# A convolution-attention network: the order of four stages changed, and its projections made in f16

**Profile.** One profiled execution on the slowest core, in us unless ns is written; L12 is line 12 of the kernel. 1 busy time (PEld: TensorE's weight loads), 2 busy tenths in 40 slices (PEclk: granted clock), 3 DMA queues, 4 the chain that ended last, 5 costly groups with the idle time before them and its releaser, 6 DMA issues. The chain is left out here.

```text
span 5210.4 us, 96578 instructions
## 1 busy us (share of the span) xinstructions
PE 4343.3 (83%) x33952; PEld 2542.1 (49%) x33952; DVE 3113.3 (60%) x5236; ACT 2376.8 (46%) x3652; POOL 458.8 (9%) x396
## 2 busy tenths in 40 slices
PE   6554888989755699999999999999995877772995
PEld 3333666656444344444444444455552434332994
DVE  3212665644365677777777777777772566665333
ACT  1012444432232255555555555555553555553662
POOL 0001000000000000000000000000002344421331
PEclk9787999999877699999999999999997988886997
DMA  2333443435523301111020202020003222213436
GB/s 92 109 80 78 92 91 86 92 109 166 162 81 95 89 29 50 40 37 47 37 54 36 54 29 59 32 55 36 30 28 92 78 64 86 68 37 109 134 91 182
DMA packets 289739, 392.92 MB, mean 75 GB/s; under 512 B 84307, under 2 KB 264335, under 8 KB 280495
## 3 DMA queue, kind: packets, MB, share of 16 engines
q1 hardware_dynamic: 265570, 292.19, 21.5%
q10 hardware_dynamic: 12016, 67.13, 3.1%
q0 software_dynamic: 11776, 28.14, 1.6%
HBM read 193.43 MB, written 193.84 MB: 74 GB/s over the span
## 5 line engine op out<-in xcount | busy, mean ns | idle before, releaser
L1423 DVE TENSOR_REDUCE kpart<-kmps 128x1 f32<-128x448 f32 x2744 | 1580.7, 621 | 253.2 <-PE kmps L1331 246.6
L1393 ACT ACTIVATE kprob<-kscore 128x896 f32<-128x896 f32 x1400 | 1278.2, 917 | 946.8 <-PE kscore L1347 946.8
L1357 PE MATMUL kacc<-kprob,kvs 128*64 128x448 f32 x5600 | 1306.1, 543 | 10.0 <-ACT kprob L1393 10.0
L1331 PE MATMUL kmps<-kks,kqs 96*64 96x448 f16 x5488 | 927.8, 359 | 27.3 <-DMA kvs<-scratch_gv 25.6
L1347 PE MATMUL kscore<-kqs,kks 97*64 97x448 f16 x5600 | 775.7, 354 | 12.4 <-DMA kqs<-kmt 6.6
L1331 PEld LDWEIGHTS kmps<-kks,kqs 96*64 96x64 f16 x5488 | 323.6, 109 | 499.7 <-DVE kpart L1423 207.9
L1347 PEld LDWEIGHTS kscore<-kqs,kks 97*64 97x64 f16 x5600 | 328.9, 110 | 450.1 <-issue 319.6
L1357 PEld LDWEIGHTS kacc<-kprob,kvs 128*64 128x64 f32 x5600 | 385.2, 137 | 236.0 <-ACT kprob L1393 103.3
L561 PE MATMUL hscore<-hnaug,hcaug 128*112 128x280 f32 x896 | 253.5, 427 | 126.9 <-DMA hnaug<-in_onehot_dram 108.3
L494 ACT COPY hprobT<-htps 100x448 f32<-100x448 f32 x224 | 108.7, 535 | 320.9 <-PE htps L576 320.9
L561 PEld LDWEIGHTS hscore<-hnaug,hcaug 128*112 128x112 f32 x896 | 155.5, 184 | 192.7 <-DMA hnaug<-in_onehot_dram 108.5
(11 more groups left out here) (260 smaller groups left out, 5192.5 us busy)
## 6 DMA issues: line engine op xcount, KB each, us to landing
scratch_xrows<-kfill ACTq DMA_DIRECT2D x56, 1040.0 KB, 4.0
ext<-scratch_xrows SPq DMA_DIRECT2D x56, 260.0 KB, 3.1
hcaug<-scratch_caug SPq DMA_DIRECT2D x28, 462.0 KB
cy<-scratch_yrows SPq DMA_DIRECT2D x28, 448.0 KB, 12.9
hnaug<-scratch_nmap SPq DMA_DIRECT2D x28, 434.0 KB
hvwin<-scratch_vmap SPq DMA_DIRECT2D x112, 100.0 KB
kqs<-scratch_gq SPq DMA_DIRECT2D x48, 196.0 KB, 6.0
kks<-scratch_gk SPq DMA_DIRECT2D x24, 392.0 KB, 7.5
```

What stands on the lines that cost most here:

```text
L1331: last = nc.tensor.matmul(mps[h * QT:(h + 1) * QT, m % NMB, 0:CHUNK], qs[target][0:SPLIT, chunk, h, j * QT:(j + 1) * QT], ks[target][0:SPL ...
L1357: ins = nc.tensor.matmul(acc[at:at + 2 * HD, 0:CHUNK], vs[s][:, kt, h, :, :].rearrange("p a d -> p (a d)"), prob[:, kt % NPB, h, :], start ...
L1393: nc.scalar.activation(prob[:, kt % NPB, :, :], score[:, kt % 2, :, 0:CHUNK], ACT.Exp, scale=float(HD) ** -0.5).then_inc(expd, 1)
L1423: nc.vector.tensor_reduce(part[:, j, kc:kc + 1], mps[:, m % NMB, 0:CHUNK], AX.X, ALU.max).then_inc(reduced, 1)
```

**Starting point.**

| what | value |
|---|---|
| median of 3 runs | 5207.48 us (5202.05 to 5210.22) |
| profiled execution | 5212.05 us, span 5210.4 us |
| TensorE matmul busy | 4343.3 us, 83% of the span |
| VectorE busy | 3113.3 us, 60% |
| ScalarE busy | 2376.8 us, 46% |
| GpSimd busy | 458.8 us, 9% |
| mean granted TensorE clock | 0.912 |

**Task.**

```python
# x: (2, 256, 56, 56), so 2 * 3136 = 6272 tokens of 256 channels
h = groupnorm(x)                                  # 32 groups, statistics over a whole image
k, q, v = (einsum('bchw,ndc->bndhw', h, W) for W in (Wk, Wq, Wv))
x = x + window_attention(k, q, v, rel_h, rel_w)   # 8 heads, a 7x7 window around each pixel, softmax
t = tokens(x)                                     # (2, 3136, 256)
n = layernorm(t)
g = global_mha(n, g_in_w, g_out_w)                # 8 heads over all 3136 tokens of an image
l = local_mha(n, t_in_w, t_out_w)                 # 4 heads, a window of 5 tokens
f = silu(concat(g, l) @ fus_w1.T + b) @ fus_w2.T + b
y = layernorm(n + f)
y = layernorm(y + silu(y @ ffn_w1.T + b) @ ffn_w2.T + b)
t = t + y
z = layernorm(t)
p = softmax(z @ gate_w + gate_b)                  # 8 experts, the two largest are kept
t = t + sum_over_2(p_e * (gelu(z @ W1[e] + b1[e]) @ W2[e] + b2[e]))
```

**Change tried.** Conv maps: the weights for the relative positions are built after the first image's normalisation, the padded image is zeroed by GpSimd, the second image's statistics are taken between evictions of the first image's value maps, and it is normalised between the first evictions of the row terms. The three parts of the augmented map are stored as soon as each is evicted. The block ends without waiting for those stores; the conv attention waits for them ahead of the second image's strips. Its one-hot rows are loaded from the ScalarE queue, its memsets are shared by GpSimd and VectorE, and TensorE waits for the rows of the first strip buffer alone.

Token projections: weights (times 64) and tokens are split into f16 high and low parts, and each f32 product becomes three f16 products; ScalarE writes an f32 copy of q and k, from which VectorE takes the low part.

Token block: the lists become functions called in an order. On TensorE the gate logits and `var2` move from the end of a step to behind the next step's first fusion product. On VectorE the probabilities go ahead of the first `lo1` and the centring ahead of the second.

Experts: the table is loaded first, weights are split one expert at a time between the first tiles, and every expert gets at least one tile, so that tile n never needs an expert beyond n. The second bias goes through DRAM on 128 partitions.

```diff
 # conv maps, VectorE
+                for n in range(IMGS * NG):
...
+                        evacuate(1, n).then_inc(ev[1], 1)
+                        if b + 1 < IMGS:
+                            slot = (i - NCH * CT) // 2
+                            if 0 <= slot < CPI:
+                                part_stats(b + 1, 2 * slot)
+                                last = part_stats(b + 1, 2 * slot + 1)
+                                if slot == CPI - 1:
+                                    aggregate(last)
...
+                            if i == c_end + 1:
+                                normalise(b + 1, 0)
+                            if i == c_end + 5:
+                                normalise(b + 1, 1)
 # conv maps, stores
-                    wait_all_evacuated(sp, (b + 1) * NG)
+                    wait_all_evacuated(sp, b * NG + c_end)
...
+                            sp.dma_start(aug(g, h, slice(0, HD)), flat(cmap[h * HD:(h + 1) * HD, g, :, :, :, :])).then_inc(c_stored, 16)
...
+                        wait_all_evacuated(sp, b * NG + c_end + SROWS * (g + 1))
...
+                        wait_all_evacuated(sp, b * NG + w_start + WW // XG * (g + 1))
...
-                sp.wait_ge(stored, IMGS * stored_img)
 # conv attention
+                sp.dma_start(ident[:, :], io["ident"]).then_inc(ld_w, 16)
+                load_strip(0)
                 for m in range(NV):
                     load_values(m)
+                load_strip(1)
...
-                t.wait_ge(ld_w, 16 * (1 + 2 * HEADS))
+                t.wait_ge(ld_w, 16)
...
+                        ge(t, (ld_h[half], 16 * HEADS))
...
+                            a.dma_start(naug[x][g][HD:AUG, h, :, :].rearrange("p a b -> p (a b)"), io["onehot"]).then_inc(ld_h[x], 16)
 # token projections, TensorE and ScalarE
-                                last = nc.tensor.matmul(bank[:, 0:CHUNK], wt[:, k, w * C + m * P:w * C + (m + 1) * P], xl[:, half, k, :],
-                                                        start=k == 0, stop=k == CT - 1)
+                                for n, (p, q) in enumerate(SPLITS):
+                                    last = nc.tensor.matmul(bank[:, 0:CHUNK], w16[:, src, p, k, w * C + m * P:w * C + (m + 1) * P], x16[:, half, q, k, :],
+                                                            start=k == 0 and n == 0, stop=k == CT - 1 and n == 2)
...
+                            nc.scalar.activation(wide[:, j % 2, :], src, ACT.Identity, bias=bg[:, 2 * w + m:2 * w + m + 1], scale=1.0 / WSCALE)
...
-                        evacuate(c, half, range(half_g, NG))
+                        evacuate(c, half, range(half_g, 7))
+                        if more:
+                            high(c + 1, 1 - half)
+                        evacuate(c, half, range(7, NG))
 # token block, TensorE and VectorE
+                    fusion_up(a, 0)
+                    gate_logits(d)
+                    variance("var2", c, after("ysq2", c, 1))
+                    for m in range(1, FT):
+                        fusion_up(a, m)
+                    token_mean(c)
...
+                    probabilities(d)
+                    hidden_low(0, a, 0)
+                    token_centre(c)
+                    hidden_low(0, a, 1)
+                    top_two(d)
 # experts
-                t.wait_ge(w_lo, 2 * EXPERTS)
...
+                    if n < EXPERTS:
+                        t.wait_ge(w_lo, 2 * (n + 1))
...
                 for n in range(NST):
+                    if n + 1 < EXPERTS:
+                        high_weights(n + 1)
```

More of the change, by code:

```diff
@@ L177, in conv_maps @@
         ps = ctx.enter_context(nc.psum_tensor("gps", [P, 8, 512], F32))
-        loaded_img, loaded_w = sem("g_loaded_img"), sem("g_loaded_w")
+        loaded_img, loaded_w = [sem(f"g_loaded_img{k}") for k in range(CT)], sem("g_loaded_w")
+        cleared = sem("g_cleared")
         zeroed = sem("g_zeroed")
@@ L266, in wait_staging @@
             if b and i in (c_start, c_start + 1):
-                eng.wait_ge(stored, b * stored_img)
+                eng.wait_ge(c_stored, b * stored_img)
+            if b and i in (c_end, c_end + 1):
+                eng.wait_ge(r_stored, b * stored_img)
+            if b and i == w_start:
+                eng.wait_ge(w_stored, b * stored_img)
         with nc.Block() as block:
@@ L282, in _ @@
                 for b in range(IMGS):
[L283 to L286, removed]
+                    if b + 1 < IMGS:
+                        sp.wait_ge(normed, (b + 1) * CT)
+                        load_image(b + 1)
                     for s in range(NCH):
@@ L309, in _ @@
                     sp.wait_ge(half, 16 * IMGS * NVG // 2)
+            @block.gpsimd
+            def _(g):
+                nc.gpsimd.memset(xpad[:, :, :, :], 0.0).then_inc(cleared, 1)
+                nc.gpsimd.memset(bdwide[:, :, :, :, :], 0.0).then_inc(cleared, 1)
             @block.vector
@@ L318, in link, with part_stats, aggregate @@
                     v.wait_ge(step, done[0])
[L320 to L347, removed]
+                def part_stats(b, j):
+                    k, s = divmod(j, CPI)
+                    v.wait_ge(loaded_img[k], 16 * (b + 1))
+                    return nc.vector.bn_stats(stats[:, k, s, :], img[:, k, s * CHUNK:(s + 1) * CHUNK])
+                def aggregate(last):
                     link(last)
@@ L358, in _, with inverse, normalise @@
                     link(nc.vector.tensor_scalar(var[:, :], var[:, :], EPS_GN, None, ALU.add))
+                def inverse(b):
                     v.wait_ge(std_done, b + 1)
                     link(nc.vector.reciprocal(rstd[:, :], var[:, :]))
+                def normalise(b, k):
                     if b:
[L362 to L371, removed]
+                        v.wait_ge(grp, (b - 1) * NG + c_end)
+                    nc.vector.tensor_scalar(xpad[:, k, PADW:PADW + HH, PADW:PADW + WW],
+                                            img[:, k, :].rearrange("p (a b) -> p a b", b=WW),
+                                            gstat[:, k, 0:1], rstd[:, k:k + 1], ALU.subtract, ALU.mult).then_inc(normed, 1)
@@ new lines, in _ @@
+                nc.vector.memset(relh[:, :, :], 0.0).then_inc(zeroed, 1)
+                nc.vector.memset(relw[:, :, :], 0.0).then_inc(zeroed, 1)
+                nc.vector.memset(bdh[:, :, :, :, :], 0.0)
+                for j in range(CT * CPI):
+                    last = part_stats(0, j)
+                aggregate(last)
+                deviation(0)
+                variance(0)
+                inverse(0)
+                v.wait_ge(cleared, 1)
+                for k in range(CT):
+                    normalise(0, k)
@@ L373, in _, with root @@
             @block.scalar
             def _(a):
-                for b in range(IMGS):
-                    a.wait_ge(step, STEPS_PRE + b * STEPS_IMG + 7)
+                def root(b):
+                    a.wait_ge(step, STEPS_A[b] + 7)
                     nc.scalar.activation(var[:, :], var[:, :], ACT.Sqrt).then_inc(std_done, 1)
[L378 to L382, removed]
+                root(0)
@@ L384, in _, with group_mean @@
+                for n in range(IMGS * NG):
+                    b, i = divmod(n, NG)
+                    if evac_engine(n) == 0:
+                        a.wait_ge(grp, n + 1)
+                        wait_staging(a, b, i)
+                        evacuate(0, n).then_inc(ev[0], 1)
+                        if b + 1 < IMGS and i == c_start + 6:
+                            root(b + 1)
             @block.tensor
             def _(t):
-                t.wait_ge(loaded_w, 16 * (7 + 2 * HPG))
-                for b in range(IMGS):
-                    t.wait_ge(step, STEPS_PRE + b * STEPS_IMG + 2)
+                def group_mean(b):
+                    t.wait_ge(step, STEPS_A[b] + 2)
@@ L393, in _ @@
+                group_mean(0)
+                group_deviation(0)
+                for b in range(IMGS):
                     t.wait_ge(normed, (b + 1) * CT)
@@ L396, in _ @@
                         kind, s, m = groups[i]
+                        if b + 1 < IMGS and i == c_start:
+                            group_mean(b + 1)
+                        if b + 1 < IMGS and i == c_start + 4:
+                            group_deviation(b + 1)
                         if n >= NB:
@@ L464, in conv_attention @@
         ld_w = sem("h_ld_w")
+        ld_h = [sem(f"h_ld_h{x}") for x in range(2)]
         ld_s = [sem(f"h_ld_s{x}") for x in range(2)]
@@ L467, in conv_attention @@
         ld_r = [sem(f"h_ld_r{x}") for x in range(2)]
-        ones_set, padded = sem("h_ones_set"), sem("h_padded")
+        ones_set = sem("h_ones_set")
+        padded = [[sem(f"h_padded{x}{g}") for g in range(NHG)] for x in range(2)]
         s_done = sem("h_s_done")
@@ L544, in _ @@
                             sp.wait_ge(s_done, 2 * STEPS * (u + 1))
+                            if u + 2 == STRIPS:
+                                for part in (c_stored, r_stored, w_stored):
```

(138 more changed lines are left out.)

481 lines of the change are left out of this document (280 added, 201 removed), and 9 rows, old and new, of the table ORDER.

**Estimate beforehand.** No single resource was taken to bound the kernel: four stages run one after another, so savings add. Terms of 118, 59, 42 and 25 us sum to 244 us, giving 4965 us, range 4910 to 5045.

**Outcome.** Faster: a run takes 5.5% less time than it did.

The kernel takes 4922.61 us (median of 4 runs, 4910.52 to 4930.69) against 5208.85 us before (4 runs): a ratio of 0.9449, 95% interval 0.9425 to 0.9473. The profiled execution took 4918.25 us, its span 4916.5 us, the mean granted TensorE clock 0.932 (0.912 before).

The account below looks back on a forecast made before the run.

Parts of the forecast that it names:

- 118: Conv maps and start of the conv attention: predicted sum in us of 38, 73 and 7 removed.
- the experts' term: Experts: TensorE's 36.5 us wait for all weights shrinks to the first expert's; splits load ScalarE; 25 us net saved.
- Token block: predicted 42 us: Token block: centring and probabilities moved ahead, a fusion product filling TensorE's wait; 3 us in each of 14 steps.
- a fusion product fills TensorE's wait for the variance: Token block, TensorE: claimed as part of the 3 us saved in each of 14 steps.
- Conv maps: predicted 45 us: Conv maps: about 38 us saved between the images, 7 us by weights and zeroing off the first image's start.
- the second image's statistics go under the first image's products: Conv maps: second image's statistics and normalisation done during the first image; about 38 us go.
- The idle time taken, 46 us: Conv maps, between the images: TensorE taken as idle for 15.9 us and then 30 us.
- The cost of normalising between evictions: Conv maps: normalising the second image between evictions costs perhaps 7 us, leaving about 38 us saved.
- Start of the conv attention: predicted 73 us: Before the conv attention: earlier stores, split memsets, two load queues, eight awaited one-hot loads cut TensorE's 108.3 us wait.
- The forecast's 35 us for the first score: Before the conv attention: TensorE's wait estimated at 35 us after the change, from 108.3 us.
- Projections: predicted 59 us: Projections: TensorE full; f16 products cut a chunk from 22.5 to 18.3 us, over fourteen chunks.
- the slower course in the forecast: Whole kernel: projections plus 105 us, no saving at attention's start, token order plus 140 us; about 5300 us, chance 0.02.

**Why the prediction was right, and where its terms were off.**

The direction and the range (4910 to 5045 us) held: 4922.61 us, near the range's lower end. The predicted time, 4965 us, was 42 us too high, the sum of terms that missed on both sides. Some of the agreement is luck: the conv maps gave 26 us more than forecast and the start of the conv attention 39 less, so that these two together came to 105.1 us against 118, and the experts' term came out at its size with another cause than the one given.

**Main cause.** Four stages that run one after another each became shorter. Of the 293.9 us between the two spans the conv maps with their start gave 71.4, the wait ahead of the first attention score 61.5, of which the attention lost 27.8 again, the token block 100.3, the projections 65.5 less 3.2 ahead of them, the experts' part 23.8, and the rest of the kernel 2.4. The largest single stage is the token block, 660.0 to 559.7 us, and it comes from the two engines' orders: with both put back the block took 660.3 us and the kernel 5021.96 us. With VectorE's order alone put back the block took 604.6 us, with TensorE's alone 582.5. The changes of the conv maps, the projections and the experts were not put back one by one; what is said of them here is read from the two traces.

**Token block: predicted 42 us, measured 100.** The forecast named the right chain, the centring and the second subtraction, and priced it at 3 us a step. The step that failed is that price: it was set from averages of two waits and a single subtraction. In the time order, the centring follows the start of the second variance by 21.6 us before and 12.8 after. Before, the chain ran through all four fusion products, their SiLUs and the second subtraction to the probabilities; both orders shorten that one chain, so together they gave more than apart (100.6 against 67.7 us). A wait of ScalarE for the centring, 91.5 us in 12 steps, was 7.6 us a step of room that the forecast had in hand, and 4.2 of it went. That a fusion product fills TensorE's wait for the variance was true only in part: 1.74 us of idle time stayed ahead of the variance, of 2.15 there and 1.68 ahead of the gate logits. The granted clock of the block's steady part rose from 0.85 to 0.96 as TensorE's waits shrank (0.85 again with both orders put back); how much of the gain it carries by itself was not isolated.

**Conv maps: predicted 45 us, measured 71.4** (13.0 at the start, 58.4 from the first map product to the last). That the second image's statistics go under the first image's products was right. The idle time taken, 46 us, was only what two fixed stretches of 30 us showed; the wait itself was 52.8 us, followed by 4.8 us for the normalisation, with two small products between, 59.5 us in all. The cost of normalising between evictions, put at 7 us, was about 1.3 by the lengths of the two images' products (4.1 us more for the first, 2.9 less for the second), although TensorE now waits 14.01 us for the second image's statistics among the first image's products. The start gave 13 us and not 7.

**Start of the conv attention: predicted 73 us, measured 33.7.** The wait ahead of the first score fell by 61.5 us (108.3 to 46.8), but the attention itself grew by 27.8 us (602.7 to 630.5). The step that failed is that only the first score was priced and not the loads moved behind it: the residual is now loaded behind the value windows and the second strip, and VectorE waits 20.58 us for it. With the residual loaded ahead of the windows the attention took 604.8 us. The forecast's 35 us for the first score was also short of 46.8: the sixteen one-hot loads, eight of which it awaits, took 42.79 us to issue from ScalarE's queue, as they had taken 40.04 from SyncE's, and the value windows that SyncE issued beside them took 44.89 us where they had taken 8.77 alone. The Trainium skill, in "DMA: Bandwidth & Descriptors", section "Issuing engines are not separate DMA queues", says that DMAs started by different engines run on the same 16 DMA engines and interleave there. The trace agrees as far as it goes, by the value windows' 44.89 us; no run isolated it.

**Projections: predicted 59 us, measured 65.5** (330.7 to 265.2), less 3.2 us for splitting the weights ahead of the first one. Right: TensorE is full for 30 of 30 us before and after, so that the stage became shorter by what three f16 products cost less than one f32 product, and the chain and the stores that might have slowed it did not. DMA moved 220 GB/s there.

**Experts: predicted 25 us, measured 23.8** (38.9 gained up to the first expert product, which includes the token block's last part, and 15.1 lost after it). The forecast put the loss down to ScalarE's splits in the first eight tiles. The trace shows it elsewhere: TensorE waits for token tiles, whose loads stand in SyncE's queue behind those of weights, and these wait in turn for the splits to free their staging buffer (29.9 us in five waits of SyncE). Three such waits, of 4.17, 1.63 and 3.98 us, the first of them ahead of the turn of a tile at 4512.89 us, make 9.8 of the 15.1 us.

The price of the slower course in the forecast, about 5300 us, does not follow from its terms. If the projections take 105 us more, the attention's start saves nothing and the token block takes 140 us more, then the 59, 73 and 42 us saved go too, and 4965 us become 5384.

**What to carry to other kernels.**

Price a reorder from a few steps in order of time, from the instruction that starts the chain to the one that ends it, not from averages of waits: two small moves on the same chain may be worth more together than apart. When a start is moved forward, list what was loaded ahead of it and is now loaded behind it; a load of 2 us to issue, put last, cost 20.58 us of waiting in the conv attention. A stretch with no work in it, between two images or ahead of a stage, is worth its whole length in the trace, from the last product to the next, and not what a fixed grid of stretches shows of it.

**What the runs showed of the hardware.**

GpSimd's multiply and subtraction of two SBUF operands stretch VectorE's instructions that run beside them. With both orders put back, VectorE's `mequal<-mequal,mbefore`, which reads two operands from SBUF, took 1976 ns on average, and 425 with GpSimd's work on the attention rows cut to 8 columns. The centring, which reads one operand from PSUM, took 1.07 to 1.09 us in either case. The Trainium skill, in "SBUF — State Buffer", section "Who interferes with whom", says that a VectorE instruction with two SBUF inputs contends with a GpSimd instruction that reads SBUF, and that one with at most one does not, outside VectorE's 2-port modes. The durations of these two agree. `msel<-mrank`, with one SBUF input, took 523 ns on average with GpSimd's work and 181 without; in which mode it ran no run shows. Unexpected was how little of it reached the time: with the old orders `mequal` and the two `mpicked` behind it took 3.8 us a step more, yet the block lost 12.9 us in its 14 chunks, and 13.6 under the new orders, where GpSimd stretched other instructions.

The second variance's four records in a step took 3.33 us at a granted clock of 0.50 before, and 1.74 us at 1.00 in a step with VectorE's order alone put back: the two levels, 1.2 and 2.4 GHz. Before, TensorE had been idle for 1.68 us ahead of the gate logits and for 2.15 us ahead of the variance; with a fusion product ahead of the gate logits, it was idle only for 1.74 us ahead of the variance. In the changed kernel these records took from 1.74 to 3.10 us behind the same 1.74 us, so that the new order keeps the higher level in some steps and only in part in others.
